# A two-layer transformer on one core: units of the first layer in another order, and the causal mask added by VectorE instead of TensorE

## The edit

The four mask matmuls of a head and the bf16 identity go. VectorE adds the mask to the diagonal block or blocks of each bank (256, 128 and 128 columns), waits for its own write, and takes the maxima. The semaphore of a bank now rises with its last product.

In the first layer the loop becomes three parts: unit 0 alone, units 1 to 3 each with the unit before, and the end of unit 3. In the middle part the orders of TensorE, VectorE, ScalarE and GpSimd are altered, the router is cut in two on VectorE, and the scatters are divided otherwise. The out product does its matmuls with 128 rows first and those with 64 rows behind them.

```diff
 def score_max(g):                                    # VectorE
     for n, tiles in enumerate(SCORE_BANKS):
         v.wait_ge(s_s, 3 * g + n + 1)
+        diagonal = DIAGONALS[n]
+        v.tensor_tensor(diagonal, diagonal, causal[:, 0:diagonal.shape[-1]], ALU.add).then_inc(s_msk, 1)
+        v.wait_ge(s_msk, 3 * g + n + 1)
         for i in tiles:
...
+DIAGONALS = (bank[2][:, 2 * P:4 * P], bank[3][:, P:2 * P], bank[4][:, 3 * P:4 * P])
...
 def scores(g):                                       # TensorE
     for tiles in SCORE_BANKS:
         for i in tiles:
-            mm3(score(i), parts(q2, lambda t: t[:, i * P:(i + 1) * P]),
-                parts(k2, lambda t: t[:, 0:(i + 1) * P]), i == tiles[0], False)
-    for tiles in SCORE_BANKS:
-        for i in tiles:
-            ins = mm(score(i)[:, i * P:(i + 1) * P], ident_bf[:], causal[:], start=False,
-                     stop=(i == tiles[-1]))
+            ins = mm3(score(i), parts(q2, lambda t: t[:, i * P:(i + 1) * P]),
+                parts(k2, lambda t: t[:, 0:(i + 1) * P]), True, True)
         ins.then_inc(s_s, 1)
...
 def out_product(u, ab):                              # TensorE
...
     for i in range(NT):
-        dst = bank[(6, 4)[ab] + i // 2][:, (i % 2) * D:(i % 2 + 1) * D]
-        at = slice(i * P, (i + 1) * P)
         for par, src in enumerate((ge[u % 2], go[u % 2])):
-            mm(dst, src[:, 2 * ab, at], wo_all[:, par, :], start=(par == 0), stop=False)
-            ins = mm(dst, src[half, SPLIT_ROW, at], wo_rest[half, par, :], start=False, stop=(par == 1))
+            mm(dst(i), src[:, 2 * ab, i * P:(i + 1) * P], wo_all[:, par, :],
+               start=(i % 2 == 0 and par == 0), stop=False)
+    for i in range(NT):
+        for par, src in enumerate((ge[u % 2], go[u % 2])):
+            ins = mm(dst(i), src[half, SPLIT_ROW, i * P:(i + 1) * P], wo_rest[half, par, :], start=False,
+                     stop=(i % 2 == 1 and par == 1))
...
+# TensorE, the order of the first layer
+conv_products(0, 0, (0, 1, 2, 3)); gate_products(0, (0, 1, 2, 3))
+conv_products(0, 1, (0, 1, 2, 3)); gate_products(0, (4, 5))
+conv_products(0, 2, (0, 1, 2, 3)); gate_products(0, (6, 7, 8, 9, 10, 11))
+first_turn(1)
+for y in range(1, NU):
+    x = y - 1
+    pe.wait_ge(s_hl, 4 * y + 4)
+    conv_products(y, 0, (0, 1, 2, 3))
+    gate_products(y, (0, 1, 2, 3))
+    square_sums(x, 0)
+    gate_products(y, (4, 5))
+    square_sums(x, 1)
+    gate_products(y, (6, 7))
+    square_sums(x, 2)
+    gate_products(y, (8, 9, 10, 11))
+    for r in range(RT):
+        rms_turn(x, r)
+    conv_products(y, 1, (0, 1, 2, 3))
+    out_product(x, 0)
+    conv_products(y, 2, (0, 1))
+    out_product(x, 1)
+    conv_products(y, 2, (2, 3))
...
-                gate_products(y, (6, 7, 8, 9))
-                square_sums(x, 2)
-                gate_products(y, (10, 11))
-                conv_products(y, 1, (0, 1, 2, 3))
-                for r in range(RT): rms_turn(x, r)
-                conv_products(y, 2, (0, 1))
-                out_product(x, 0)
-                conv_products(y, 2, (2, 3))
-                out_product(x, 1)
...
+# VectorE, units 1 to 3
+    for r in range(RT): rotate_scan(x, r)
+    conv_angle(y, 0)
+    rms(x)
+    conv_value(y, 0); reduce_angle(y, 0)
+    for r in range(RT): gated(x, r)
+    conv_angle(y, 1); conv_value(y, 1); reduce_angle(y, 1)
+    residual(x, 0); unit_stats(1, xu[x % 3], 0)
+    conv_angle(y, 2)
+    residual(x, 1); unit_stats(1, xu[x % 3], 1)
+    unit_norm(1, s_ln2)
...
-                conv_angle(y, 0); conv_value(y, 0)
-                rms(x)
-                reduce_angle(y, 0); conv_angle(y, 1)
-                for r in range(RT): gated(x, r)
-                conv_value(y, 1); reduce_angle(y, 1); conv_angle(y, 2)
-                for ab in range(2):
-                    residual(x, ab); unit_stats(1, xu[x % 3], ab)
-                unit_norm(1, s_ln2)
```

More of the change, by code:

```diff
@@ L70 @@
 GATHER = 2
+SCATTERS = (0, 6, 11, 16)
 NG = NB * NH
@@ L101, in two_layer_program @@
         ident = sb("ident", [P, P])
-        ident_bf = sb("ident_bf", [P, P], BF16)
-        causal = sb("causal", [P, P], BF16)
+        causal = sb("causal", [P, 2 * P], BF16)
         xs = [sb(f"xs{i}", [P, NT, D]) for i in range(3)]
@@ L325, in two_layer_program @@
         s_s = sem("scores_bank")
+        s_msk = sem("score_masked_bank")
         s_mx = sem("score_max_bank")
@@ L468, in _ @@
             pool.memset(ident[:], 0.0).then_inc(s_made, 1)
-            pool.memset(ident_bf[:], 0.0).then_inc(s_made, 1)
             pool.memset(causal[:], 0.0).then_inc(s_made, 1)
@@ L472, in _ @@
             pool.memset(headsum[:], 1.0).then_inc(s_made, 1)
[L473 to L476, removed]
+            pool.wait_ge(s_made, 4)
+            pool.affine_select(out=ident[:], in_=ident[:], compare_op=ALU.not_equal, fill=1.0, base=0,
+                               pattern=[[-1, P]], channel_multiplier=1).then_inc(s_made2, 1)
             pool.affine_select(out=causal[:], in_=causal[:], compare_op=ALU.is_ge, fill=NEG, base=0,
-                               pattern=[[-1, P]], channel_multiplier=1).then_inc(s_made2, 1)
+                               pattern=[[0, 2], [-1, P]], channel_multiplier=1).then_inc(s_made2, 1)
             pool.affine_select(out=headsum[:], in_=headsum[:], compare_op=ALU.is_ge, fill=0.0, base=0,
                                pattern=[[-PAIRS, 4]], channel_multiplier=1).then_inc(s_made2, 1)
-            pool.wait_ge(s_made2, 4)
+            pool.wait_ge(s_made2, 3)
             pool.affine_select(out=headsum[:], in_=headsum[:], compare_op=ALU.is_ge, fill=0.0, base=PAIRS - 1,
@@ L511, in scatter @@
                         xm[i // NT][:, i % NT, :], None).then_inc(s_sc[u % 2], 16)
[L513 to L526, removed]
+            for r in range(RT):
+                beta_taken(0, r)
+            for y in range(1, NU):
+                for r in range(RT):
+                    gate_taken(y - 1, r)
+                for r in range(RT):
+                    if y >= 2:
+                        scatter(y - 2, SCATTERS[r], SCATTERS[r + 1])
+                    beta_taken(y, r)
+            for r in range(RT):
+                gate_taken(NU - 1, r)
+                scatter(NU - 2, SCATTERS[r], SCATTERS[r + 1])
+            scatter(NU - 1, 0, 2 * UT)
             def low_qk_weights(g, e, r):
@@ L581, in _ @@
         def _(sc):
-            sc.wait_ge(s_made2, 5)
+            sc.wait_ge(s_made2, 4)
             def high(dst, src, done, scale=1.0):
@@ L666, in spread_rms, with router_norm @@
                               ).then_inc(s_re, 1)
+            def router_norm(u):
+                if u >= 1:
+                    sc.wait_ge(s_sc[(u - 1) % 2], 16 * 2 * UT * ((u - 1) // 2 + 1))
+                unit_apply(u, 1, xu[u % 3], xm, s_xm, s_ln2)
             def router_input(u):
@@ L688, in _ @@
             input_high(0)
[L689 to L737, removed]
@@ new lines, in _ @@
+            tap_angle(0, 0)
+            tap_value(0, 0)
+            gates(0, (0, 1, 2, 3))
+            whole_turns(0, 0)
+            tap_angle(0, 1)
+            sin_cos(0, 0)
+            tap_value(0, 1)
+            gates(0, (4, 5))
+            whole_turns(0, 1)
+            tap_angle(0, 2)
+            sin_cos(0, 1)
+            tap_value(0, 2)
+            gates(0, (6, 7))
+            whole_turns(0, 2)
+            gates(0, (8, 9))
+            sin_cos(0, 2)
+            gates(0, (10, 11))
@@ new lines, in _ @@
+            unit_apply(1, 0, xu[1], xn1, s_xn1, s_ln1)
+            input_high(1)
+            for y in range(1, NU):
+                x = y - 1
+                tap_angle(y, 0)
+                tap_value(y, 0)
+                gates(y, (0, 1))
+                squares(x, 0)
+                gates(y, (2, 3))
+                gates(y, (4, 5))
+                squares(x, 1)
+                squares(x, 2)
+                gates(y, (6, 7))
+                whole_turns(y, 0)
+                gates(y, (8, 9))
+                spread_rms(x)
+                gates(y, (10, 11))
+                sin_cos(y, 0)
+                tap_angle(y, 1)
+                tap_value(y, 1)
+                whole_turns(y, 1)
+                sin_cos(y, 1)
+                tap_angle(y, 2)
+                whole_turns(y, 2)
+                tap_value(y, 2)
+                router_norm(x)
+                router_input(x)
+                sin_cos(y, 2)
+                router_exp(x)
+                if y + 1 < NU:
+                    unit_apply(y + 1, 0, xu[(y + 1) % 3], xn1, s_xn1, s_ln1)
+                for n in range(4):
+                    shared_silu(x, n)
+                if y + 1 < NU:
+                    input_high(y + 1)
@@ L739, in tile_input @@
+            x = NU - 1
+            for r in range(RT):
+                squares(x, r)
+            spread_rms(x)
+            router_norm(x)
+            router_input(x)
+            router_exp(x)
+            for n in range(4):
+                shared_silu(x, n)
```

(140 more changed lines are left out.)

## The computation

```python
# layer 0: mixer (6 heads of 64), then a mixture of 16 experts (top 2) with 2 shared ones
q, k, v = (causal_depthwise_conv(h @ W, conv) for W, conv in ...)   # 384 columns, 4 taps
alpha, beta = sigmoid(h @ Wa), sigmoid(h @ Wb)
new_state = rotate(state, phi) * alpha + beta * rotate(v, psi)       # a scan over the tokens
out_t = rotate(new_state, -theta)
x = x + (out * rms * rms_w * silu(h @ Wg)) @ Wo
x = x + shared(layernorm(x)) + top2_experts(layernorm(x))
# layer 1: attention, 16 heads of 128, then a gated FFN (688)
scores = einsum('biph,biqh->biqp', k, q)
mask = tril(ones((512, 512)))
attn = softmax((scores * mask - 1e10 * (1 - mask)) / sqrt(128))
out = einsum('df,bqf->bqd', W_O, z_flat)
x = x + silu(x_ @ gate.T) * (x_ @ up.T) @ down.T                     # x_ = layernorm(x)
```

## Baseline

| What | before |
|---|---|
| time, median of 3 runs | 2523.93 us |
| the profiled execution's own time | 2520.94 us |
| its span | 2519.2 us |
| PE busy | 2258.9 us (90%), 13314 matmuls |
| VectorE (DVE) busy | 1776.1 us (71%) |
| ScalarE (ACT) busy | 1344.1 us (53%) |
| from 60 to 120 us: PE, DVE busy | 37.07, 46.45 of 60 us |
| from 450 to 500 us: PE, DVE busy | 33.97, 31.04 of 50 us |
| from 500 to 550 us: PE, DVE busy | 29.35, 25.79 of 50 us |
| from 900 to 2519 us: PE, DVE, ACT busy | 1556.38, 1159.89, 1005.07 of 1619 us |

### One profiled run, no edit

How to read it: one execution, slowest core, us unless ns; L and a number is a source line. 1 busy time by engine, 2 the same in 40 slices (tenths; PEclk the granted TensorE clock), 3 DMA queues, 4 the chain that set the end, 5 groups by cost and what they waited for, 6 DMA issues and landing times. The chain is left out here.

```text
span 2519.2 us, 37441 instructions
## 1 busy us (share of the span) xinstructions
PE 2258.9 (90%) x13314; PEld 1904.0 (76%) x13314; DVE 1776.1 (71%) x3849; ACT 1344.1 (53%) x3105; POOL 544.3 (22%) x518
## 2 busy tenths in 40 slices
PE   4697979676995989999999999999999999999996
PEld 3465656443764888888888988988988888898885
DVE  3868777533997687776777677677677777767663
ACT  3433333201553656575576567557557656756752
POOL 0211304032011422311322232131222122122210
PEclk9898989756998999999999999999999999999998
DMA  7001000031653111211211111121121111111100
GB/s 260 0 1 38 30 17 34 17 134 62 188 157 97 55 34 51 72 39 34 76 43 47 59 59 39 43 76 34 42 73 51 35 63 58 36 55 39 46 15 9
DMA packets 88533, 145.92 MB, mean 58 GB/s; under 512 B 8352, under 2 KB 55840, under 8 KB 88352
## 3 DMA queue, kind: packets, MB, share of 16 engines
q1 hardware_dynamic: 67104, 112.07, 14.0%
q0 software_dynamic: 6144, 16.79, 2.0%
q10 hardware_dynamic: 15104, 14.68, 1.7%
HBM read 105.76 MB, written 37.75 MB: 57 GB/s over the span
## 5 line engine op out<-in xcount | busy, mean ns | idle before, releaser
L833 ACT ACTIVATE pr<-bank,negmax 128x128 f32<-128x128 f32 (+3 forms) x512 | 263.0, 526 | 264.6 <-DVE negmax L1281 264.6
L541 POOL TENSOR_TENSOR wo_low<-wraw_o,wo_high 128x256 fp32r<-128x256 f32 x128 | 94.7, 740 | 955.0 <-ACT wo_high L586 955.0
L1281 DVE TENSOR_REDUCE negmax<-bank 128x1 f32<-128x128 f32 (+3 forms) x512 | 215.3, 483 | 66.9 <-PE bank L1693 66.7
L531 POOL TENSOR_TENSOR wqk_low<-wraw,wqk_high 128x512 fp32r<-128x512 f32 x128 | 165.3, 1292 | 338.7 <-ACT wqk_high L586 338.7
L949 DVE TENSOR_TENSOR p_low<-bank,p_high 128x512 fp32r<-128x512 f32 (+1 forms) x384 | 206.9, 593 | 9.6 <-ACT p_high L586 1.1
L1307 DVE SCALAR_TENSOR_TENSOR xs<-bank,rinv,xs 128x256 f32<-128x256 f32 x512 | 211.3, 476 | 1.6 <-PE bank L1424 1.5
L1422 PE MATMUL bank<-h_high,wqk_high 128*128 128x512 f32 x512 | 207.9, 406 | 2.2 <-DVE h_low L949 2.2
L1423 PE MATMUL bank<-h_low,wqk_high 128*128 128x512 f32 x512 | 207.0, 404 | 0.0
L1424 PE MATMUL bank<-h_high,wqk_low 128*128 128x512 f32 x512 | 206.0, 402 | 0.0
L1422 PE MATMUL bank<-wo_high,z_high 128*128 128x256 f32 x512 | 155.5, 304 | 42.0 <-issue 33.8
L586 ACT ACTIVATE p_high<-bank 128x512 fp32r<-128x512 f32 (+1 forms) x384 | 172.7, 529 | 0.7 <-PE bank L1704 0.7
(11 more groups left out here) (285 smaller groups left out, 6461.6 us busy)
## 6 DMA issues: line engine op xcount, KB each, us to landing
wraw<-in_wpair SPq DMA_DIRECT2D x64, 512.0 KB, 4.1
wraw<-in_wpair SPq DMA_DIRECT2D x64, 256.0 KB, 4.3
wraw_o<-in_wpair SPq DMA_DIRECT2D x64, 256.0 KB, 2.6
tokens_by_expert<-zero SPq DMA_DIRECT2D x10, 1024.0 KB, 10.7
xt<-tokens_by_expert SPq DMA_DIRECT2D x40, 256.0 KB, 3.2
expert_results<-ey ACTq DMA_DIRECT2D x40, 256.0 KB, 3.6
wres<-in_wexp SPq DMA_DIRECT2D x1, 6144.0 KB, 20.0
xs<-x_between_stages SPq DMA_DIRECT2D x8, 512.0 KB, 4.5
```

What stands on the lines that cost most here:

```text
L531: pool.tensor_tensor(low, wraw[r][:, 2 * e * D:2 * (e + 1) * D], high.bitcast(F32), ALU.subtract).then_inc(s_wq, 1)
L541: pool.tensor_tensor(wo2[e][1][:], wraw_o[r][:, e, :], wo2[e][0][:].bitcast(F32), ALU.subtract).then_inc(s_wo, 1)
L833: ins = sc.activation(pr[:, i, 0:(i + 1) * P], score(i), ACT.Exp, bias=negmax[:, i:i + 1], accum_out=rsum[:, i:i + 1])
L1281: ins = v.tensor_reduce(negmax[:, i:i + 1], score(i), AX_X, ALU.max, negate=True)
```

## Forecast, written ahead of the run

The second layer was taken as bound by TensorE, while in the first TensorE waits for others. 2524 - 23 (second layer) - 15 (first layer) = 2486 us, range 2460 to 2512.

## Timing with the edit

Run time went down by 4.3%.

The changed kernel takes 2416.49 us (median of 4 runs, 2415.04 to 2417.39), the kernel before beside it 2524.8 us (4 runs, 2522.93 to 2525.81). The ratio is 0.957, with a 95% interval of 0.9559 to 0.9582: 108 us less, where 38 were forecast. The forecast range (2460 to 2512 us) does not hold it.

A forecast was written before the change was run, and what follows sets the result against it.

The forecast's parts named there:

- the term of 15 us for the whole first layer: First layer: the new order and the out product's grouping together take 15 us off, uncertain in size.
- the four mask matmuls: Second layer: removing them frees TensorE for 0.21 us in each of 128 heads, 27 us, about 23 us left.
- Heads that gain nothing: Second layer, heads with an expert mix: the projection waits 0.50 us for z_low; some 20 heads take 4 us off.
- The adds: VectorE, second layer: 512 columns in three instructions take about 1.0 us, begin earlier and stay off the path.
- The way to the slower side: VectorE gets 1.0 us more per head, delays z_low or q_low 0.3 us; order loses 10 us: about 2540 us; slower 0.08.
- perhaps half of 20.6 us, partly hidden: First layer's out product: fewer changes between 128 and 64 rows, at 0.37 us weight-load idle for each of 56 matmuls.
- the squares (32.0 us): First layer: TensorE waits 32.0 us for squares; the new order puts their sums nearer to their inputs.
- the second norm (24.6): First layer: TensorE waits 24.6 us for the second norm in front of the router.
- The convolution products that come earlier: First layer, unit 0: the new order brings its convolution products earlier; no separate size given.

## Review

### Why the prediction was right in its direction and wrong in its size

The forecast was 2486 us, and the kernel takes 2416.49.

**The main cause.** The step that failed is the term of 15 us for the whole first layer; the traces show 76.8 us there. The gain of 108 us is four gains, and each was measured by undoing that part alone: with the out product's matmuls back in alternating order the kernel took 2449.01 us (32.5 us more than the changed kernel), with the order of the middle units back 2448.68 us (32.2), with the masks back on TensorE 2442.46 us (26.0), and with unit 0's order back 2427.96 us (11.5). Together that is 102 us, of which 76 are the first layer's.

**The second layer: the total right, by two errors that cancel.** The forecast took the four mask matmuls for 0.21 us of TensorE in each head, 27 us, less 4 for heads in which TensorE waits for VectorE anyway. Undoing it cost 26.0 us, and the trace has 26.6. Heads that gain nothing exist, as forecast, but they are 31 and not 20; in them TensorE's idle time ahead of the out projection grew from 25.7 to 33.4 us. In 92 of the others a head became 0.27 us shorter on average and not 0.21: behind the masks the out projection's first matmul also took 0.20 us to the next start, and 0.12 without them. So the total came out near by luck as much as by the mechanism. The adds were forecast at 1.0 us a head and off the path. They take 0.42, 0.29 and 0.29 us, 1.0 us together, the first of them before the last score product ends. Their row in the changed kernel (count, then ns, least, median and most):

```profile
L1315 DVE TENSOR_TENSOR bank<-bank,causal x384: 289/290/433, 752.0 to 2355.3; 128x128 f32<-128x128 f32 x128, 128x256 f32<-128x256 f32 x64
```

The way to the slower side, VectorE holding up most heads, did not come.

**The out product, mis-sized.** Within the 15 us the forecast took "perhaps half of 20.6 us, partly hidden" for it; with its order alone put back the kernel took 32.5 us more. The forecast counted only the idle time of the weight loads ahead of the 64-row matmuls, and only to 550 us, in the middle of the last unit's out product (534.2 to 569.6 us). The loads that change back to 128 rows wait as long. To 495 us, in the kernel before, weight-load waits:

```profile
PEld bank L1498 <- issue: 15.9, 48, 0.3
PEld bank L1497 <- issue: 13.9, 42, 0.3
```

And little of it is hidden: with the order alone put back, the out products of that trace took 36 us longer and the first expert tile came 32.0 us later. Rows of TensorE, in the kernel before and after, in one half of a middle unit at full clock:

```profile
309.81 0.70 PE L1497 MATMUL bank<-wo_all,go 128*128 128x256 f32 x2
310.44 0.70 PE L1498 MATMUL bank<-wo_rest,go 64*128 64x256 f32 x2
```
```profile
275.01 0.59 PE L1536 MATMUL bank<-wo_all,ge 128*128 128x256 f32 x2
275.44 0.59 PE L1536 MATMUL bank<-wo_all,go 128*128 128x256 f32 x2
```

One fp32 product (two records) starts 0.63 us after the last with a change of rows and 0.43 without: 0.20 us for each change. With 28 changes fewer in a unit that is 5.5 us (the two halves took 20.1 and then 14.6 us), in three units. With the matmuls in pairs, half the changes, the two halves took 16.8 us. The Trainium skill, in "TensorEngine Tiling (Array Packing)", Key Properties, says that changing the tiling mode drains TensorE. The trace fits that, if the change from 128*128 to 64*128 in these rows is such a change of mode: the weight load stands idle for 0.33 us at each of them and overlaps the matmuls without one. A drain itself no row shows.

**The clock of the last unit, missed.** The larger half of the out product's gain is in the last unit, 35.4 us before and 17.4 after. In front of it TensorE stands idle for two thirds of the time, mostly at 1.2 GHz. In the kernel before the clock was at 2.4 GHz as the out product began, fell after three products, and stayed at 1.2 GHz to its end, though the profile shows TensorE busy for 35.36 of 35.40 us. By windows, before:

```profile
534.20:536.20 2.00, 2.00 (x7) 0.94 (x7) 0.00 (x0) 0.00 (x0) 0.00 (x0) 0.94 1.03 418
536.20:569.60 33.40, 33.36 (x59) 14.43 (x58) 2.69 (x6) 0.00 (x0) 0.00 (x0) 0.50 0.25 102
```

With the rows grouped it began at 1.2 GHz and rose to 2.4 GHz 5.7 us into the out product (0.84 over the 17.4 us). The other traces agree. In the five with grouped rows (the changed kernel, and those with the masks, the middle order, unit 0's order or one line of ScalarE put back) the last unit's out product takes 16.5 to 17.6 us. In the three with more changes it takes 35.4 us (before), 36.9 (the order alone put back, clock 0.50) and 32.1 (in pairs, clock 0.50). Starts at the low clock, with a change of rows (before) and without (after):

```profile
549.94 1.22 PE L1498 MATMUL bank<-wo_rest,go 64*128 64x256 f32 x2
551.09 1.22 PE L1497 MATMUL bank<-wo_all,ge 128*128 128x256 f32 x2
```
```profile
482.39 1.06 PE L1536 MATMUL bank<-wo_all,go 128*128 128x256 f32 x2
483.24 1.06 PE L1536 MATMUL bank<-wo_all,ge 128*128 128x256 f32 x2
```

They are 1.15 and 0.85 us apart, so a change costs 0.30 us at this clock. As an estimate, 28 changes are 8.4 of the 18.0 us, and the clock is the other 9.6. The Trainium skill, in "TensorE: Matmul & The Clock Gate", section "A second HAM failure mode: psum-queue depth-cycling", describes short idle times of TensorE between groups of matmuls, with which the clock oscillates. Here the clock stayed low without oscillating, and the profile shows no idle time between these matmuls; that the changes of rows count as such idle times is not shown.

**The middle order, missed.** The forecast named two waits, for the squares (32.0 us) and for the second norm (24.6), and took 15 us for the whole layer with the out product in it, without going through them one by one. With the middle order put back the kernel took 32.2 us more. In the three middle iterations the wait for the squares lost 8.2 us, that for the second norm (xm) 8.9 and that for the router's input copies (hm), which the forecast did not name, 10.3; 3.7 us came back as a wait for the shared experts. In the last unit the wait for the squares stayed (18.6 and 18.9 us). With one line put back, the sine and cosine ahead of those copies, the kernel took 2428.41 us, 11.9 more: ScalarE had been doing work of the next unit while TensorE stood, and the logits behind it ran at 1.2 GHz. The wait for xm fell because a convolution product now follows the second half of the out product and fills 3.0 of the 8.2 us of residual, statistics and norm.

**Unit 0, named but not priced.** The convolution products that come earlier were named in the forecast, but no wait was given for them. It was in the trace: TensorE idle for 21.5 us in front of unit 1, and VectorE for 18.3 us behind ScalarE's gates. In the changed kernel the first is 9.5 us, and with unit 0's order put back the kernel took 11.5 us more.

**What stays open.** The four parts undone one at a time leave 6 us of the 108. Part of that is in no experiment: TensorE's wait for the first expert tile's input, a DMA of the scattered tokens, fell from 13.3 to 7.7 us and stayed at 6.1 to 7.8 in every kernel with a part put back. Before and after:

```profile
628.75 0.66 PE L1615 MATMUL bank<-ident,xt 128*128 128x128 f32 x2 [13.28 <-DMA xt<-tokens_by_expert]
```
```profile
552.31 0.66 PE L1667 MATMUL bank<-ident,xt 128*128 128x128 f32 x2 [7.68 <-DMA xt<-tokens_by_expert]
```

The router's cut, the order of the last unit and the division of the scatters can each have done it; they were not separated. The sum itself is loose: the kernel before took 2521.99 us beside these four runs and 2524.8 beside the changed kernel, and with that shift of 2.8 us added to each the four make 113 us.

### What to carry to other kernels

Group matmuls of one row count, and count a change of rows as a price on TensorE itself (0.20 us at full clock here, 0.30 at half), not as a hidden weight load; where TensorE comes from long idle times, the same changes can go with half clock for as long as they last. When a diff reorders stages, list every wait of the bounding engine in them before and ask of each what the new order puts there; a single figure for a whole layer missed by five times. Work of an engine that is idle at that moment, like VectorE's mask adds, is nearly free on a path that TensorE sets, if its input is signalled as soon as it is ready. What TensorE is freed of is gained only where it was not waiting anyway (31 of 127 heads gained nothing). And a total that comes out right can hide two errors: look at the distances head by head.

### What the runs showed of the hardware that was not expected

TensorE can show busy for 36.80 of 36.80 us and yet stay at a granted clock of 0.50, when its matmuls alternate between 128 and 64 rows; with half as many changes (pairs) the clock is the same, and with 2 changes in each half of the out product it rose, in all five traces. A change costs 0.20 us at 2.4 GHz and 0.30 us at 1.2 GHz (products start 1.15 us apart with one and 0.85 without), and the row "busy" does not tell it from work. The out projection's first matmul is followed after 0.12 us where it comes right behind the score products, and after 0.20 us behind the bf16 masks or behind idle time.
